# Graph attention and expert attention in one stage with one order of steps, and the products of two heads on row tiles

**Trace summary.** How to read it: one execution, slowest core, us unless ns; L and a number is a source line. 1 busy time by engine, 2 the same in 40 slices (tenths; PEclk the granted TensorE clock), 3 DMA queues, 4 the chain that set the end, 5 groups by cost and what they waited for, 6 DMA issues and landing times. The chain is left out here.

```text
span 709.6 us, 13029 instructions; the slowest of 8 cores (702.6 to 709.6 us)
## 1 busy us (share of the span) xinstructions
PE 633.8 (89%) x4422; PEld 463.7 (65%) x4422; DVE 503.7 (71%) x1607; ACT 371.1 (52%) x1030; POOL 361.3 (51%) x599
## 2 busy tenths in 40 slices
PE   2999999998999999999999996898866899999932
PEld 1778888884777777777777774555544677776621
DVE  5454554348999999999999997256757535676673
ACT  1123322325888888888888883534440334333310
POOL 2541111125899999999999996035554302030110
PEclk9999999998999999999999999777997799999975
DMA  7110000000000000000000000110000000000000
GB/s 193 34 51 15 16 16 1 1 1 1 1 1 1 1 1 2 2 1 2 1 2 1 1 1 28 33 30 17 17 1 0 1 1 1 2 1 10 1 8 15
DMA packets 11190, 9.13 MB, mean 13 GB/s; under 512 B 3061, under 2 KB 10614, under 8 KB 11126
## 3 DMA queue, kind: packets, MB, share of 16 engines
q1 hardware_dynamic: 10624, 8.29, 4.1%
q10 hardware_dynamic: 502, 0.01, 0.0%
HBM read 7.77 MB, written 0.52 MB: 12 GB/s over the span
## 5 line engine op out<-in xcount | busy, mean ns | idle before, releaser
L801 POOL TENSOR_TENSOR r_scale<-r_spread,minus_half 128x2 f32<-128x2 f32 x240 | 168.9, 704 | 30.3 <-DVE r_spread L916 18.3
L836 PE MATMUL r_p_z<-ffn_w,r_hT 128*128 128x128 f32 x960 | 172.6, 303 | 0.0
L836 PEld LDWEIGHTS r_p_z<-ffn_w,r_hT 128*128 128x128 f32 x960 | 126.5, 192 | 29.1 <-issue 0.7
L60 DVE BATCH_NORM_STATS2 r_bn<-r_h 128x6 f32<-128x256 f32 x240 | 103.6, 431 | 8.7 <-ACT r_h L858 2.7
L854 ACT ACTIVATE r_t<-r_p_z 128x256 f32<-128x256 f32 x232 | 89.0, 384 | 28.7 <-PE r_p_z L836 11.0
L858 ACT ACTIVATE r_h<-r_h 128x256 f32<-128x256 f32 x240 | 98.3, 410 | 0.0
L825 PE MATMUL r_p_hT<-ident,r_h 128*128 128x128 f32 x480 | 94.6, 279 | 1.9 <-POOL r_h L807 1.9
L911 DVE SCALAR_TENSOR_TENSOR r_h<-r_t,r_p_z 128x256 f32<-128x256 f32 x232 | 93.4, 403 | 0.0
L868 ACT ACTIVATE r_hT<-r_p_hT 128x256 f32<-128x256 f32 x240 | 90.6, 378 | 2.9 <-PE r_p_hT L825 2.9
L807 POOL TENSOR_SCALAR r_h<-r_h,r_scale 128x128 f32<-128x128 f32 x210 | 79.0, 376 | 0.0
L898 DVE TENSOR_SCALAR r_h<-r_h,r_scale 128x128 f32<-128x128 f32 x240 | 73.3, 306 | 0.4 <-POOL r_scale L801 0.4
(11 more groups left out here) (312 smaller groups left out, 1201.6 us busy)
## 6 DMA issues: line engine op xcount, KB each, us to landing
g_adj<-in_adj SPq DMA_DIRECT2D x8, 256.0 KB, 3.0
a_adj<-in_adj SPq DMA_DIRECT2D x8, 256.0 KB, 2.6
x<-in_x SPq DMA_DIRECT2D x8, 128.0 KB, 7.2
g_w<-in_conv SPq DMA_DIRECT2D x1, 576.0 KB, 10.2
g_w<-in_conv SPq DMA_DIRECT2D x1, 512.0 KB, 8.0
out<-x SPq DMA_DIRECT2D x4, 128.0 KB, 1.8
g_w<-in_wih SPq DMA_DIRECT2D x1, 384.0 KB, 10.8
w_late<-in_w_late SPq DMA_DIRECT2D x1, 322.0 KB
```

The source lines that it names most:

```text
L60: return dve.bn_stats(six, two_tiles.rearrange("p t d -> p d t"))
L801: pool.tensor_tensor(scale[:, g, :], spread[:, g, :], c["minus_half"][:, 0:TG], ALU.pow)\
L836: last = pe.matmul(bank[:, a, :], hT[:, g, a, :], w[:, :], start=False, stop=True, skip_group_check=True)
```

**Starting point.**

| what | before |
|---|---|
| median of 3 runs | 709.9 us |
| profiled execution, its own time | 711.3 us |
| its span, slowest core | 709.6 us |
| spans of the cores | 702.6 to 709.6 us |
| mean granted TensorE clock of the cores | 0.936 to 0.945 |
| busy: TensorE, VectorE, ScalarE, GpSimd | 633.8, 503.7, 371.1, 361.3 us |
| granted clock from 445 to 555 us, the graph part of the stage | 0.78 |
| VectorE in the stage: gain and offsets of the expert norms (L1860, L1863) | 3.4 + 1.7 + 1.7 us |
| VectorE in the stage: cast of the keys (L1740), sum over experts (L1831) | 3.3 us, 7.9 us |
| TensorE's longest waits in the stage: for the last norm (L1863), for maxima (L1757), for the sigmoid (L1143) | 12.6, 6.9, 4.0 us |

**Reference program.**

```python
# graph attention, 4 heads of 32, for each batch
X, q, k = (heads(lrelu(x_norm @ W)) for W in (W_lin, W_q, W_k))
att = sigmoid(q @ k.T * 32 ** -0.5)             # heads x 256 x 256
adj_h = adj * att
dis = sum(adj_h, -1) ** -0.5
Y = (dis[:, None] * adj_h * dis[None, :]) @ X
x = x + layernorm(Y) * g + b
# heads and experts: NH = 4 heads, NE = 4 experts, D = 32
sx = x_norm @ hl_w.T + hl_b
q = einsum('bnsd,neod->bneso', sx, wq)          # four queries for each head
k, v = sx @ wk.T, sx @ wv.T
att = softmax(q @ k.T * D ** 0.5 + causal)
qkv = att @ v
...                                             # gate over the experts, weighted mix, residual
fx = layernorm(mixed + resid) * ln_g + ln_b
hx = layernorm(fx + fc2(relu(fc1(fx)))) * fnorm_g + fnorm_b
out = hx * softmax(hx @ fgate_w.T)
```

**Change tried.** Both functions become one stage. Every piece of work is a small function, and each engine has one list of them that is gone through 46 times; a number beside each piece says how many steps the batch lags. Graph batches come at one step each, the core's own first and then the four shared ones; the expert batches come at three steps each. A job of the experts now holds two heads: the products run over 32 rows each, at two row positions, into two banks, and there is one read-out for both (maxima: one reduction of 128 x 1024; weights: one exponential). The zero-padded keys `kT` and the per-head `pick` go. The graph weights and the expert weights have buffers of their own. The sum over experts is two additions instead of a reduction over a strided view. Gain and offset of the two expert norms are computed on GpSimd.

```diff
-    JOBS = len(ROUNDS) * H
+    PAIRS = H // 2
+    JOBS = len(ROUNDS) * PAIRS
+        p_max, p_t = p_s[:, 0:2, :], p_s[:, 2:4, :]
...
-            bank = p_s[:, n % 2, :]
-            for e in range(count):
-                pe.matmul(bank[:, e * width:(e + 1) * width], qu[:, b % 2, start + e, to * P:(to + 1) * P],
-                          ku[:, b % 2, h, 0:width], start=e == 0, stop=False, skip_group_check=True)
+                after(pe, s["top_ready"], b * JOBS + i)
+                pair_heads = [(k, (i % PAIRS) * 2 + k) for k in range(2)]
+                for e in range(count):
+                    for k, h in pair_heads:
+                        r = rows_of(h)
+                        pe.matmul(p_max[:, k, e * width:(e + 1) * width], qu[r, b % 2, first + e, to * P:(to + 1) * P],
+                                  ku[r, b % 2, 0:width], start=e == 0, stop=False, tile_position=(h * HD, 0),
+                                  skip_group_check=True)
...
-                pe.matmul(bank[:, e * P:(e + 1) * P], pick[:, h, e, :], topT[:, to * P:(to + 1) * P],
-                          start=e == 0 and frm != to, stop=False, skip_group_check=True)
-            product(pe, bank, (ku[:, q, h, keys], kr[:, q, h, keys]), (qu[:, q, :, queries], qr[:, q, :, queries]),
-                    False, True).then_inc(s["t_psum"], 1)
+                        pe.matmul(p_t[:, k, e * P:(e + 1) * P], pick[r, e, :], topT[r, q, to_q],
+                                  start=e == 0 and frm != to, stop=False, tile_position=(h * HD, 0),
+                                  skip_group_check=True)
+                for n, (key, query) in enumerate(((ku, qu), (kr, qu), (ku, qr))):
+                    for k, h in pair_heads:
+                        r = rows_of(h)
+                        last = pe.matmul(p_t[:, k, :], key[r, q, keys], query[r, q, :, to_q], start=False, stop=n == 2,
+                                         tile_position=(h * HD, 0), skip_group_check=True)
+                last.then_inc(s["t_psum"], 1)
...
-            act.activation(wT[:, n // H, n % H, :], p_t[:, n % 2, :], ACT.Exp, scale=HD ** 0.5)\
-               .then_inc(s["weighed"], 1)
+                act.activation(wT[:, i // PAIRS, h:h + 2, :], p_t, ACT.Exp, scale=HD ** 0.5).then_inc(s["weighed"], 1)
...
-                dve.tensor_reduce(mixed[:, :, :], prod[:, :, :, :].rearrange("p j e c -> p j c e"), AX.X, ALU.add)\
+                dve.tensor_tensor(half[:, :, :, :], prod[:, :, 0:2, :], prod[:, :, 2:4, :], ALU.add)\
+                   .then_inc(s["half_ready"], 1)
+                dve.wait_ge(s["half_ready"], b + 1)
+                dve.tensor_tensor(mixed[:, :, :], half[:, :, 0, :], half[:, :, 1, :], ALU.add)\
...
-            dve.tensor_tensor(norm_gain[:, k, :, :], norm_unit[:, k, :, :], gain, ALU.mult)\
-               .then_inc(norm_s[k]["gain"], 1)
+                pool.tensor_tensor(norm_gain[:, k, :, :], norm_unit[:, k, :, :], gains, ALU.mult)\
+                    .then_inc(norm_s[k]["gain"], 1)
...
+            for n in range(STEPS_ALL):
+                own(n - 18, maxima, 2)
+                graph(n - 10, turn_result)
+                own(n - 22, values0)
...
+                own(n - 19, maxima, 5)
+                own(n - 28, first_fc)
+                own(n - 21, weights, 2)
+                graph(n - 6, project_qk)
...
+                graph(n - 6, score)
```

More of the change, by code:

```diff
@@ L1476, in prepare, with project_qk @@
                 for j in range(J):
-                    last = pe.transpose(p_in[:, j * P:(j + 1) * P], xn[:, q, j, :], ident[:, :])
+                    last = pe.transpose(p_x[:, j * P:(j + 1) * P], xn[:, g % 2, j, :], ident[:, :])
                 last.then_inc(s["xT_psum"], 1)
-            elif part == 1:
-                pe.wait_ge(s["xT_ready"], b + 1)
-                pe.matmul(p_in[:, N:2 * N], w_hl, xT[:, :], start=True, stop=True).then_inc(s["sx_psum"], 1)
-            else:
+            def project_qk(g):
+                pe.wait_ge(s["xT_ready"], g + 1)
+                after(pe, s["degree_ready"], g - 2)
+                for n in range(2):
+                    last = pe.matmul(p_in[:, n * N:(n + 1) * N], w[:, 1 + n, :], xT[:, g % 2, :], start=True, stop=True)
+                last.then_inc(s["qk_psum"], 1)
@@ new lines, in turn_adj @@
+            def turn_adj(g):
+                pe.wait_ge(adj_loaded[g % 2], 16 * (g // 2 + 1))
+                after(pe, s["ah0_ready"], g)
+                if g == 1:
+                    pe.wait_ge(s["ah1_ready"], 1)
+                for m in range(J):
+                    for j in range(J):
+                        last = pe.transpose(p_kv[:, m * N + j * P:m * N + (j + 1) * P],
+                                            adj[:, g % 2, j, m * P:(m + 1) * P], ident[:, :])
+                last.then_inc(s["adj_psum"], 1)
@@ new lines, in by_head, with degree_rows @@
+            def by_head(dst, g, stat):
+                for m in range(J):
+                    for h in range(H):
+                        last = pe.matmul(dst[rows_of(h), :], stat(m, h), ah[:, g % AHS, h, m * N:(m + 1) * N],
+                                         start=m == 0, stop=m == J - 1, tile_position=(0, h * HD),
+                                         skip_group_check=True)
+                return last
+            def degree_rows(g):
+                pe.wait_ge(s["ah0_ready"], g + 1)
+                pe.wait_ge(s["ah1_ready"], g + 1)
+                if g <= 5:
+                    after(pe, s["qk_ready"], g + 3)
+                if g == 6:
+                    pe.wait_ge(s["exT_ready"], 1)
+                if g == 7:
+                    pe.wait_ge(s["sx_ready"], 1)
+                by_head(p_in[:, 0:N], g, lambda m, h: c["ones"][:, 0:HD]).then_inc(s["degT_psum"], 1)
@@ new lines, in degrees, with result @@
+            def degrees(g):
+                pe.wait_ge(s["degT_ready"], g + 1)
+                for j in range(J):
+                    last = pe.matmul(p_in[:, N + j * H:N + (j + 1) * H], degT[:, j * P:(j + 1) * P], head_row[:, :],
+                                     start=True, stop=True)
+                last.then_inc(s["degree_psum"], 1)
+            def result(g):
+                pe.wait_ge(s["lin_dis_ready"], g + 1)
+                after(pe, s["y_ready"], g)
+                by_head(p_y[:, 0:N], g, lambda m, h: lin_dis[:, g % 2, m, rows_of(h)]).then_inc(s["yT_psum"], 1)
@@ new lines, in turn_result, with turn_head @@
+            def turn_result(g):
+                pe.wait_ge(s["yT_ready"], g + 1)
+                for j in range(J):
+                    last = pe.transpose(p_y[:, N + j * P:N + (j + 1) * P], yT[:, j * P:(j + 1) * P], ident[:, :])
+                last.then_inc(s["y_psum"], 1)
+            def turn_head(k):
+                pe.wait_ge(s["heads_xn_ready"], k + 1)
+                after(pe, s["heads_sT_ready"], k)
+                for j in range(J):
+                    last = pe.transpose(p_y[:, j * P:(j + 1) * P], heads_xn[:, k % 2, j, :], ident[:, :])
+                last.then_inc(s["heads_xT_psum"], 1)
@@ new lines, in multiply_head, with return_heads @@
+            def multiply_head(k):
+                pe.wait_ge(s["heads_xT_ready"], k + 1)
+                pe.matmul(p_y[rows_of(k), N:2 * N], w_hl[:, rows_of(k)], heads_xT[:, k % 2, :], start=True, stop=True,
+                          tile_position=(0, k * HD), skip_group_check=True).then_inc(s["heads_s_psum"], 1)
+            def return_heads(_):
+                pe.wait_ge(s["heads_sT_ready"], B_HEAD)
+                for j in range(J):
+                    last = pe.transpose(p_y[:, j * P:(j + 1) * P], heads_sT[:, j * P:(j + 1) * P], ident[:, :])
+                last.then_inc(s["heads_psum"], 1)
@@ new lines, in turn_own, with multiply_own @@
+            def turn_own(b):
+                pe.wait_ge(s["exn_ready"], b + 1)
+                if b == 0:
+                    pe.wait_ge(s["degree_ready"], 6)
+                after(pe, s["topT_ready"], b - 1)
+                for j in range(J):
+                    last = pe.transpose(p_in[:, j * P:(j + 1) * P], exn[:, b % 2, j, :], ident[:, :])
+                last.then_inc(s["ex_psum"], 1)
+            def multiply_own(b):
+                pe.wait_ge(s["exT_ready"], b + 1)
+                if b == 0:
+                    pe.wait_ge(s["degree_ready"], 7)
+                if b == 3:
+                    pe.wait_ge(s["g_low"], 1)
+                pe.matmul(p_in[:, N:2 * N], w_hl, exT[:, :], start=True, stop=True).then_inc(s["sx_psum"], 1)
@@ L1580, in mix, with weight_sums @@
-        def mix(b, n, part):
-            if n == 0 and part == 0:
-                pe.wait_ge(s["out_ready"], b * 2 + 2)
-                pe.wait_ge(s["topT_ready"], min(b + 2, B_OWN))
+                return last
+            def weight_sums(rounds):
+                to = len(rounds) - 1
+                for n in rounds:
+                    for e in range(E):
+                        for h in range(H):
```

(165 more changed lines are left out.)

1233 lines of the change are left out of this document (539 added, 694 removed).

**After the run.** The kernel now needs 2.9% less time.

The kernel takes 688.8 us after the change (median; 686.9 to 694.5) and 710.6 us before: ratio 0.971, 95% interval 0.964 to 0.979. In some executions one or more cores had a lower clock and took longer; the ratios, the times of the experiments and the cores on which I read stretches leave these out (the kernel before is at 709.9 us without its one such execution).

A forecast was written before the change was run, and what follows sets the result against it. TensorE was taken as the limit among the expert jobs, busy 100.1 of 105 us at clock 0.97. The sum 53.6 - 5 - 9, about 40 us off 709.9, gave 670 us, range 646 to 694.

The forecast's parts named there:

- The product groups halve, 53.6 us less work: Expert jobs on TensorE: maxima, three weight products and picks on two 32-row strips, busy time 107.2 us becoming 53.6.
- My evidence for the overlap: Graph scores: 128 matmuls of 32 rows, mean 533 ns, busy only 13.0 us where end to end they would be 68.
- its waits (4.0 us for the sigmoid): TensorE's named waits, mostly for the last norm (12.6 us), maxima (6.9) and the sigmoid (4.0).
- its clock (0.78): Granted clock in the graph part, read as 0.78 against 0.97 among the experts.
- 9 us back by a thinner middle: Middle stretch with the expert jobs: the granted clock should fall somewhat, taking 9 us off the gain.
- Idle time grows by 5 us: TensorE in the attention stage: idle time of some 50 us grows by 5, with longer norm chain and eviction waits.
- VectorE at 143 us: VectorE in the attention stage: 156.0 us busy loses 12.7 in norms, key cast and reduction, leaving 143.
- The cast of the keys: VectorE in the attention stage: the key cast loses about 2.4 of 3.3 us.
- the strongest way to be slower: Each of 48 pair jobs waits 1 us for eviction, clock near 0.75 throughout: 705 us; slower was given 0.04.

**Why the prediction was right in direction and range and wrong in its sum.**

**Main cause of the measured outcome.** The kernel went from 710.6 to 688.8 us, ratio 0.971 (0.964 to 0.979), for two reasons. I call graph part the time from TensorE's first work on a graph batch to its last, and picks stretch the time from the first to the last product that takes the row maxima off the expert scores (a pick). First, with the new order of the batches the graph part and the way from it to the first pick together take 98.3 instead of 113.0 us, 14.7 less (93.9 to 71.0 and 19.1 to 27.3, as some work moved from one to the other). Second, the row strips save 22.0 us of the picks stretch at full clock: 109.1 us with full rows and 87.1 with strips, both in the new order, with the waits ahead filled and at a granted clock of 1.00 (full rows are products over 128 rows on zero-padded keys, as before the change). The order itself gives 2.8 us there (111.9 to 109.1), some of it work moved behind the last pick. But the picks stretch fell from 115.0 to 101.2 us only, by 13.8, because half clock cost 14.1 us of it after the change and 3.1 before. The end, behind the last pick, got 4.3 us longer, and of that only 0.4 is known: it went when gain and offset of the norms were put back on VectorE. By whole kernels, 709.9 us before became 700.5 with the new order and full rows and 688.8 with the strips, about 9 and 12 us.

**The product groups halve, 53.6 us less work: the step that failed.** The prediction halved the busy times of the maxima, the weight products and the picks. These did fall, 107.2 to 61.9 us, but they never were TensorE's time. A matmul's record runs on while the next one streams, so groups that follow each other closely count the same moments twice: in the stage before, all groups of matmuls add up to 282.8 us where the engine was busy for 214.4. From start to start, picks and products of two heads took 1.94 us and take 1.08. The maxima of 256 columns took 0.72 with their mask and take 0.67; those of 128 columns took 0.80 without it and take 0.60. Why the strips overlap so little in these f32 matmuls, where eight bf16 picks of 128 columns take 0.21 us and four took 0.19, no run shows. The 0.86 us of 24 pairs are 20.6 us, most of the 22.0 that were measured. My evidence for the overlap, 128 matmuls of 32 rows in 13.0 us, was right for matmuls that overlap and said nothing on what the full-row ones cost. The Trainium skill, "TensorE: Matmul & The Clock Gate", section "Part 3: Packing small matmuls — row/col tiling", gives 3.07 times for four row tiles of 512 columns; two strips here come to 2 for the products of 512 columns (0.23 us for two, 0.23 for one before), so the trace agrees that they run at once.

**The graph part was left out of the sum.** The prediction named its waits (4.0 us for the sigmoid) and its clock (0.78) and took both as given. The new order puts other batches' pieces between a piece and the one that waits for it. With two pieces of each batch put back side by side on TensorE alone the waits returned (4.4 and 4.3 us) and the kernel took 691.0 us, at a clock of 0.93 in the graph part against 0.85, so the clock hides a part of what these two cost. With unread matmuls (products into a bank that nobody reads) in the old order's waits the kernel took 704.8 us: the part shrank from 93.9 to 88.0 us, though its clock, 0.90, was above the new order's. So about 6 us are clock, and the rest is the overlap of batches over all engines, deeper buffers and the work that moved; which of the moves carries it was not tried.

**9 us back by a thinner middle: near in size, right only in part on the cause.** The prediction took 9 us off its gain since the clock should fall where TensorE has less to do. Half clock cost 11.0 us more of the picks stretch than before. With 42 unread matmuls in the waits between graph part and first weight job the first jobs ran at 1.00, four cores took 662 to 663 us where all took 678 to 685, and the kernel took 676.6 us; so the low clock begins in the waits. They are not all of it. With full rows, and no such matmuls, the clock was at 0.77 to 0.83 in the first five microseconds of the jobs and at 1.00 from then on, and with strips it stayed at 0.50 for 20 us or more on 27 of 30 cores, though TensorE is shown busy for 10.00 of every 10 us. The other three, at 0.97 or 0.98 in the last 5 us ahead of the first pick, ran on at 1.00. And with the waits filled six of seven cores fell to half clock later within the picks stretch, and none of eight did with full rows. So in these runs jobs in strips held the clock less well and were slower to bring it back; what it is in them that does so was not tried. The Trainium skill, "TensorE: Matmul & The Clock Gate", section "Part 1: The HAM clock gate (the "warmup" mystery)", says that the clock is set by how busy the engine has been of late; by that rule the stretch from 540 to 570 us should have run at 2.4 GHz, and the trace has 0.50 there. The measurement decides: the busy time of the profile was no guide to the clock of these jobs.

**Idle time grows by 5 us: wrong.** TensorE's idle time in the stage fell from 50.2 (264.6 us from 445 on, 214.4 busy) to about 39.6 us (240 us from 445 on, 200.4 busy). It grew where the prediction looked, by 0.4 us on the way to the first pick and by 0.9 at the end, and fell from 15.2 to 5.4 in the graph part.

**VectorE at 143 us: right in the sum** (142.0), with luck in the parts. The cast of the keys fell by 0.8 us and not by 2.4, and the reductions for the maxima, left out of the forecast, fell from 32.5 to 29.3. VectorE was no limit: TensorE waited for reductions of a pair for 5.2 us in all and for exponentials for 1.6, so the strongest way to be slower, 1 us for each of 48 pair jobs, did not come about.

That the range held (688.8 in 646 to 694) was luck in part: one term was some 32 us too large, and the new order of the graph batches, worth 14.7, and the fall in idle time were missing.

**What to carry to other kernels.**

Price a saving on TensorE by the distance from start to start, at full clock, never by the busy times of groups that overlap. When you cut a stage at events, count the instructions in each piece, since a new order moves work across the cuts. When a stage becomes thinner, look at what comes right before its densest part: here a few waits of 1 to 2 us stood before tens of microseconds at half clock, and 42 unread matmuls in those waits gave back more than they cost. Measure what row strips give for each shape: here the products of 512 columns and the bf16 picks ran at twice the pace, the f32 maxima of 128 columns took three quarters of their time and those of 256 columns nearly all of it.

**What the runs showed of the hardware.**

- Two row strips run independently: with three products of one strip issued ahead of the other's, the first products of both start before the second ones (593.64 and 593.96 us), and the kernel takes 689.7 us against 688.8. The Trainium skill, "TensorE: Matmul & The Clock Gate", section "Part 3: Packing small matmuls — row/col tiling", has matmuls start in strict program order; this trace shows otherwise for strips in different banks.
- TensorE stayed at 1.2 GHz from 540 to 570 us while it was shown busy without a gap, with jobs of 32-row products; behind waits in the same places, jobs of 128-row products ran at 0.93 from 540 and at 1.00 from 550 us on. The clock ahead of the jobs was not the same in the two kernels.
- Even with the waits filled, cores of the strip kernel fell to half clock again later: the granted clock from 590 to 600 us was 0.67 on a core that took 662.1 us and 0.55 on one that took 674.9. With full rows and filled waits it was 1.00 from 560 to 600 us.
